# Image loads, sums of the norm and DMA issues moved between engines in a two-layer convolution kernel

## The edit

- Images 2 and 3 come in eighths of sixteen rows (256 KB each): four beside each of strips 2 and 3, and two beside each of strips 4 to 7. Their partial sums are taken as the rows arrive.
- The sums of image 1 in layer 0 are joined by a matmul, like those of image 0. The six other exchanges through DRAM are issued by SyncE among or behind a strip's stack loads; GpSimd issues none.
- A group's spectra loads are issued in four successive steps, one band each, where two of the bands shared a step.
- Four of a strip's twelve thirds are issued by ScalarE, one in each of the steps 1 to 4 of the strip before.
- Layer 1's scales, some norms, sums and splits stand at other steps, and the layers' sums are aggregated later.

Diff (declarations of semaphores and the whole-image loads are left out):

```diff
+THIRDS_BY_ACT = {1: THIRDS[0:1], 2: THIRDS[1:2], 3: THIRDS[2:3], 4: THIRDS[3:4]}
...
-STATS = [(0, 0), (0, 1), (1, 0), (0, 2), (1, 1), (0, 3), (1, 2), (1, 3)]
-
-GATHER = {1: 8, 2: 36, 3: 40, 4: 68, 5: 72, 6: 100, 7: 132}
-READ, AGGREGATE = 1, 4
-
-SUMMING = {1: range(8), 2: (17, 19, 21, 25, 27, 29, 33, 35), 3: (49, 51, 53, 57, 59, 61, 65, 67)}
-
+STATS = [(0, 0), (0, 1), (0, 2), (1, 0), (0, 3), (1, 1), (1, 2), (1, 3)]
+
+JOINED = 2
+
+
+EXCHANGE = {4: 2, 5: 3, 8: 4, 9: 5, 13: 6, 17: 7}
+
+ROWS_BESIDE = {2: {n: (2, n) for n in range(4)}, 3: {n: (2, 4 + n) for n in range(4)}}
+ROWS_BESIDE.update({4 + k: {1: (3, 2 * k), 3: (3, 2 * k + 1)} for k in range(4)})
+
+SUMMING = {1: (0, 4, 5, 7, 9, 10, 11, 12), 2: (17, 19, 20, 21, 24, 25, 27, 28), 3: (33, 35, 41, 43, 49, 52, 57, 60)}
+AGGREGATING = {1: 13, 2: 36, 3: 44, 4: 68, 5: 76, 6: 108, 7: 140}
...
-        def staged(i, parts_of_a_strip):
+        def staged(i, parts_of_a_strip, first):
 
 
             strip, at = (2, i) if i < TPS - 1 else ((i + 1) // TPS + 2, (i + 1) % TPS)
-            return strip, [parts_of_a_strip[at]] if at in parts_of_a_strip and strip < ALL else []
+            table = first if strip == 2 else parts_of_a_strip
+            return strip, [table[at]] if at in table and strip < ALL else []
...
         def load_strip(eng, strip):
 
             need(eng, s_s, (strip - 1) * TPS)
-            for k in (0, 1, 3):
+            for n, k in enumerate((0, 1, 3)):
                 _, (_, dx, _) = GROUPS[k]
                 eng.wait_ge(s_xh, splits(strip, ORDER.index(dx)))
                 for load in PAIRS_HI:
                     if load[0] == k:
                         load_pair(eng, strip, load, s_stk[strip % 2][0])
+                load_rows(eng, strip, n)
             eng.wait_ge(s_xl, splits(strip, ORDER.index(1)))
             for load in PAIRS_LO:
                 load_pair(eng, strip, load, s_stk[strip % 2][0])
+            load_rows(eng, strip, 3)
+            event = EXCHANGE.get(strip, 0)
+            if event and STATS[event][0] == 1:
+                send(eng, event)
             eng.wait_ge(s_xl, splits(strip, ORDER.index(-1)))
             for load in THIRDS:
-                load_third(eng, strip, load, s_stk[strip % 2][1])
+                if load not in sum(THIRDS_BY_ACT.values(), []):
+                    load_third(eng, strip, load, s_stk[strip % 2][1])
+            if event:
+                if STATS[event][0] == 0:
+                    send(eng, event)
+                gather(eng, event)
+
+        def load_rows(sp, strip, n):
+
+            if n in ROWS_BESIDE.get(strip, {}):
+                b, part = ROWS_BESIDE[strip][n]
+                rows = H // (2 * STRIPS)
+                sp.dma_start(x[:, b, rows * part:rows * part + rows, :].rearrange("p r w -> p (r w)"),
+                             x_in[:, b * IW + rows * BW * part:b * IW + rows * BW * (part + 1)]).then_inc(s_rows[strip], 16)
+
+        def send(sp, e):
+            l, b = STATS[e]
+            sp.wait_ge(s_st, e + 1 - JOINED)
+            sp.dma_start(sums[e], st[l][:, :, :].rearrange("p a b -> p (a b)")).then_inc(s_sent, 16)
+
+        def gather(sp, e):
+            sp.wait_ge(s_sent, 16 * (e + 1 - JOINED))
+            sp.wait_ge(s_mv, e)
+            for q in range(Q):
+                sp.dma_start(gathered[C * q:C * q + C, :, :],
+                             sums[e].rearrange("(q c) n -> c q n", q=Q)).then_inc(s_gathered, 16)
 
         def count(loads, kind):
 
...
@@ -354,22 +394,29 @@
             return {1: 0, 2: 3, 3: 5}[h] if h < 4 else GROUP * h - 8
 
         def loads_at(h, q):
-            return {2: (3, 3, 4, 4), 3: (6, 6, 7, 8)}[h][q] if h < 4 else GROUP * h - 7 + (0, 0, 1, 2)[q]
+            return {2: (3, 4, 4, 5), 3: (6, 7, 7, 8)}[h][q] if h < 4 else GROUP * h - 7 + q
...
+        def strip_stacked(eng, strip):
+
+            by_act = len(sum(THIRDS_BY_ACT.values(), []))
+            times = (strip + 1) // 2
+            eng.wait_ge(s_stk[strip % 2][0], times * 16 * len(PAIRS_HI + PAIRS_LO))
+            eng.wait_ge(s_stk[strip % 2][1], times * 16 * (len(THIRDS) - by_act))
+            eng.wait_ge(s_act_thirds[strip % 2], times * 16 * by_act)
+
         def strip_loaded(eng, strip):
 
-            for kind in range(2):
-                if strip == 0:
+            if strip == 0:
+                for kind in range(2):
                     for by, loads in enumerate(FIRST_LOADS[1]):
                         eng.wait_ge(s_first[1][by][kind], count(loads, kind))
-                else:
-                    eng.wait_ge(s_stk[strip % 2][kind],
-                                (strip + 1) // 2 * count((PAIRS_HI, PAIRS_LO, THIRDS), kind))
+            else:
+                strip_stacked(eng, strip)
 
         def load_row(eng, h, q, k, loaded):
...
@@ -440,9 +480,13 @@
                 pe.wait_ge(s_spread, l + 1)
                 mm(everywhere, ones[:, :], spread[:, l, :], start=True, stop=True).then_inc(s_top, 1)
 
-            pe.wait_ge(s_apart, 1)
-            mm(ps_o[:, 0:Q * 2 * STRIPS * 6], same, apart[:, :, :].rearrange("p q n -> p (q n)"),
-               start=True, stop=True).then_inc(s_joined, 1)
+            def join(e):
+
+                pe.wait_ge(s_apart, e + 1)
+                mm(ps_o[:, 0:Q * 2 * STRIPS * 6], same, apart[:, :, :].rearrange("p q n -> p (q n)"),
+                   start=True, stop=True).then_inc(s_joined, 1)
+
+            join(0)
             weights(0, turned[0], folded[0])
             spread_out(0, everywhere[0])
             pe.wait_ge(s_waves, 16)
@@ -523,8 +567,8 @@
                 if strip == 0:
                     for by, loads in enumerate(FIRST_LOADS[tile // (TPS // 2)]):
                         need(pe, s_first[tile // (TPS // 2)][by][kind], count(loads, kind))
-                else:
-                    pe.wait_ge(s_stk[strip % 2][kind], (strip + 1) // 2 * count((PAIRS_HI, PAIRS_LO, THIRDS), kind))
+                elif kind == 0:
+                    strip_stacked(pe, strip)
 
             def begins(tile):
                 return tile % TPS == 0 or tile == TPS // 2
@@ -538,10 +582,6 @@
                     pe.wait_ge(s_taps, TAPS * (layer(i) + 1))
 
             for i in steps():
-                if i == 3:
-                    weights(1, turned[1], folded[1])
-                if i == 4:
-                    spread_out(1, everywhere[1])
                 if i > 0 and live(i, 0):
                     need(pe, s_f, i - 1)
                     conv_begins(i)
@@ -554,11 +594,22 @@
                         t = nc.tensor.transpose(ps_ft[0:HID, q * 128:(q + 1) * 128],
                                                 g[:, k, HID * q:HID * (q + 1)], id32)
                     t.then_inc(s_ftp, 1)
+
+                if i == 7:
+                    pe.wait_ge(s_res, 1)
+                    weights(1, turned[1], folded[1])
+                if i == 8:
+                    spread_out(1, everywhere[1])
+                if i == 13:
+                    pe.wait_ge(s_res, 2)
+                    join(1)
                 if live(i, -6) and i % OUT == 2:
                     tile = i - 6
                     k = tile % (2 * OUT)
-                    if tile == 0:
+                    if tile == OUT:
                         pe.wait_ge(s_weff, LAYERS)
+                    if tile == 2 * OUT:
+                        pe.wait_ge(s_mv, JOINED)
                     need(pe, s_ft, tile + OUT)
                     need(pe, s_res, tile // OUT)
                     for q in range(Q):
@@ -729,12 +780,19 @@
                 if i < 0:
                     for dx in (ORDER[0:1], ORDER[1:])[i + LEAD]:
                         hi_part(1, dx)
-                strip, mine = staged(i, {1: 1, 3: 3, 5: 5})
+                strip, mine = staged(i, {1: 1, 3: 3, 5: 5}, {2: 1, 3: 3, 5: 5})
                 if i >= 0:
                     for part in mine:
                         hi_part(strip, ORDER[part // 2])
 
-                if i == 38:
+                strip = i // TPS + 1
+                if i >= 0 and i % TPS in THIRDS_BY_ACT and strip < ALL:
+                    act.wait_ge(s_xl, splits(strip, ORDER.index(-1)))
+                    need(act, s_s, (strip - 1) * TPS)
+                    for load in THIRDS_BY_ACT[i % TPS]:
+                        load_third(act, strip, load, s_act_thirds[strip % 2])
+
+                if i == 37:
                     hi_of_projection(1)
                 if i == 46:
                     hi_of_taps(1)
@@ -746,18 +804,6 @@
             nc.gpsimd.memset(power[:, :], -0.5).then_inc(s_power, 1)
             pool.wait_ge(s_power, 1)
             nc.gpsimd.memset(edge[1][:, :, :, :], 0.0).then_inc(s_cleared, 1)
-
-            def send(e):
-                l, b = STATS[e]
-                pool.wait_ge(s_st, e)
-                pool.dma_start(sums[e], st[l][:, :, :].rearrange("p a b -> p (a b)")).then_inc(s_sent, 16)
-
-            def gather(e):
-                pool.wait_ge(s_sent, 16 * e)
```

(80 more changed lines are left out.)

## The computation

```python
def _forward(x, W_in, W_dw, fft_weight, W_out):      # P = 8, HID = 85, DIM = 32
    B, C, H, W = x.shape
    xm = jnp.einsum('bchw,oc->bohw', x, W_in)
    x_spatial, x_freq, x_gate = jnp.split(xm, 3, axis=1)
    out_spatial = jax.lax.conv_general_dilated(x_spatial, W_dw, window_strides=(1, 1), padding='SAME',
                                               dimension_numbers=('NCHW', 'OIHW', 'NCHW'), feature_group_count=HID)
    h, w = (H // P, W // P)
    xp = x_freq.reshape(B, HID, h, P, w, P).transpose(0, 1, 2, 4, 3, 5)
    xf = jnp.fft.rfft2(xp)
    xf = xf * fft_weight
    xi = jnp.fft.irfft2(xf, s=(P, P))
    out_freq = xi.transpose(0, 1, 2, 4, 3, 5).reshape(B, HID, H, W)
    x_fused = jax.nn.gelu(x_gate, approximate=False) * (out_spatial + out_freq)
    return jnp.einsum('bchw,oc->bohw', x_fused, W_out)

def _gn(v, G=32, eps=1e-05):                         # 32 groups of one channel each
    B_, C_, H_, W_ = v.shape
    g = v.reshape(B_, G, C_ // G, H_, W_)
    m = jnp.mean(g, axis=(2, 3, 4), keepdims=True)
    s = jnp.var(g, axis=(2, 3, 4), keepdims=True)
    return ((g - m) / jnp.sqrt(s + eps)).reshape(v.shape)

# x: (4, 32, 128, 128) float32
x = x + _L0_conv_ref(_gn(x), L0_conv_W_in, L0_conv_W_dw, L0_conv_fft_weight, L0_conv_W_out)
x = x + _L1_conv_ref(_gn(x), L1_conv_W_in, L1_conv_W_dw, L1_conv_fft_weight, L1_conv_W_out)
return x
```

## Where the time went without the edit

| | |
|---|---|
| median of 3 runs | 798.68 us (793.3 to 799.22) |
| time of the profiled execution | 797.65 us |
| its span | 795.9 us |
| TensorE matmul busy | 726.7 us (91%), 12322 matmuls |
| VectorE / ScalarE busy | 542.6 us (68%) / 565.7 us (71%) |
| GpSimd busy | 646.2 us (81%) |
| mean granted TensorE clock | 0.984 of full speed |
| mean DMA rate | 177 GB/s, 140.70 MB moved |

### One profiled run, no edit

How to read it: one execution, slowest core, us unless ns; L and a number is a source line. 1 busy time by engine, 2 the same in 40 slices (tenths; PEclk the granted TensorE clock), 3 DMA queues, 4 the chain that set the end, 5 groups by cost and what they waited for, 6 DMA issues and landing times.

```text
span 795.9 us, 32072 instructions
## 1 busy us (share of the span) xinstructions
PE 726.7 (91%) x12322; PEld 619.2 (78%) x12322; DVE 542.6 (68%) x956; ACT 565.7 (71%) x1087; POOL 646.2 (81%) x1106
## 2 busy tenths in 40 slices
PE   2596999988999889998999999999999999999987
PEld 1485888867888778887888788888888988887875
DVE  7695777778777767776766676576666666666533
ACT  2674677766777668887787777777777777776754
POOL 2986888799887999889888898788797887877861
PEclk9688999999999999999999999999999999999999
DMA  7569667974577746667666667777777776778641
GB/s 296 155 172 246 158 148 190 257 178 124 141 175 168 176 122 158 170 167 187 164 160 164 162 176 188 196 188 204 190 188 197 176 201 174 199 195 204 177 124 54
DMA packets 91041, 140.70 MB, mean 177 GB/s; under 512 B 28514, under 2 KB 31322, under 8 KB 90506
## 3 DMA queue, kind: packets, MB, share of 16 engines
q1 hardware_dynamic: 64006, 110.78, 53.7%
q0 software_dynamic: 26496, 27.61, 14.2%
q10 hardware_dynamic: 388, 0.27, 0.1%
HBM read 10.91 MB, written 8.56 MB: 24 GB/s over the span
## 4 chain that ended last, share of the span: by engine, by line
PE 45%; SPq 18%; issue 10%; POOL 9%; DMA 8%; DVE 8%; ACT 2%; POOLq 0%; DVEq 0%; ACTq 0%
PE ps_s L499 18%; SPq L295 9%; PE ps_ft L554 8%; SPq L301 7%; POOL xs L378 5%; PE ps_o L565 5%; PE ps_g L505 3%; POOL yl L798 3%; PE ps_s L605 3%; PE ps_z L588 2%; DMA stack<-parts 2%; PE ps_s L603 2%; DMA sums<-st 2%; PE ps_xt L467 2%; DMA xs<-xf 2%
## 5 line engine op out<-in xcount | busy, mean ns | idle before, releaser
L499 PE MATMUL ps_s<-cw,stack 128*128 128x85 f16 (+1 forms) x7168 | 407.9, 203 | 12.2 <-DMA stack<-parts 10.1
L378 POOL DMA_DIRECT2D xs<-xf x757 | 383.4, 512 | 9.0 <-issue 7.2
L499 PEld LDWEIGHTS ps_s<-cw,stack 128*128 128x128 f16 (+1 forms) x7168 | 352.1, 99 | 40.7 <-issue 11.5
L798 POOL TENSOR_TENSOR yl<-y,yh 128x340 f16<-128x340 f32 x256 | 220.5, 864 | 105.7 <-ACT yh L726 103.2
L726 ACT ACTIVATE yh<-y 128x340 f16<-128x340 f32 x256 | 124.6, 487 | 158.7 <-DVE y L1068 129.7
L1068 DVE TENSOR_TENSOR y<-ps_z,weff 128x340 f32<-128x340 f32 x256 | 129.7, 507 | 155.6 <-PE ps_z L588 141.0
L981 DVE TENSOR_TENSOR parts<-xn,parts 128x1024 f16<-128x1024 f32 (+2 forms) x99 | 122.1, 1235 | 63.8 <-ACT parts L656 63.4
L554 PE MATMUL ps_ft<-squares_sb,g 128*85 128x128 f32 x1024 | 163.6, 283 | 1.2 <-ACT turned_results L714 1.2
L719 ACT ACTIVATE g<-ps_g,gsc 128x340 f32<-128x340 f32 x256 | 136.9, 535 | 29.9 <-PE ps_g L505 29.4
L714 ACT ACTIVATE turned_results<-ps_ft 85x512 f32<-85x512 f32 x256 | 148.0, 578 | 12.2 <-PE ps_ft L554 11.8
L1049 DVE TENSOR_TENSOR g<-ps_s,g 128x340 f32<-128x340 f32 x256 | 128.5, 502 | 12.9 <-PE ps_s L605 11.1
(11 more groups left out here) (110 smaller groups left out, 569.3 us busy)
## 6 DMA issues: line engine op xcount, KB each, us to landing
stack<-parts SPq DMA_DIRECT2D x496, 130.0 KB, 3.5
xs<-xf POOLq DMA_DIRECT2D x757, 32.0 KB, 2.6
out_y<-yo SPq DMA_DIRECT2D x16, 512.0 KB, 3.1
stack<-parts SPq DMA_DIRECT2D x124, 65.0 KB, 2.6
stack<-parts SPq DMA_DIRECT2D x124, 64.5 KB, 2.4
stack<-parts SPq DMA_DIRECT2D x124, 64.0 KB, 2.4
x<-in_x SPq DMA_DIRECT2D x3, 2048.0 KB, 11.3
x<-in_x SPq DMA_DIRECT2D x4, 512.0 KB, 5.8
```

What stands on the lines that cost most here:

```text
L378: eng.dma_start(xs[C * k:C * k + C, h % HELD, q, :], xf[C * q:C * q + C, h % 2, SPECTRA[k], :]).then_inc(loaded, 16)
L499: mm(ps_s[i % 2][:, HID * q:HID * (q + 1)], pixels(kind, i, q, dy, rows), w[0:rows, m, :], start=(q == 0 and m == 0), stop=False)
L798: nc.gpsimd.tensor_tensor(yl[:, k, :], y32[:, k, :], yh[:, k, :], ALU.subtract).then_inc(s_yl, 1)
```

## Timing with the edit

New time over old: 0.971, so faster.

| | before | after |
|---|---|---|
| median | 798.95 us (4 runs) | 775.24 us (774.68 to 776.16, 4 runs) |
| ratio | | 0.971, 95% interval 0.9668 to 0.9752 |
| span of the profiled execution | 795.9 us | 773.4 us |
| VectorE's product of tile 0 starts at | 41.94 us | 40.60 us |
| of tile 128 (layer 1 begins) | 431.28 us | 416.12 us |

The change takes 23.7 us off the median, by the ratio 20 to 27 us; the forecast was 788 us with a range of 778 to 799. The product of a tile is VectorE's multiplication by the gate (`g`); its start serves as the tile's clock. The fill is the time before tile 0. By the last three rows of the table the fill gave 1.3 us, layer 0 13.8 (389.34 to 375.52) and layer 1 7.3 (357.11 to 349.82).

What follows compares the result with a forecast made beforehand. The prediction took TensorE's pace to bound the kernel outside the fill. Its terms, 5 + 4 + 3 + 1 + 2 - 4 = 11 us, turned 798.7 into 788 us, with a range of 778 to 799.

Steps and rivals of the forecast that it cites:

- the term for SyncE's relief: Stack loads at the strips: fewer issues for SyncE bring stacks sooner, of 10.1 us TensorE waits for them; 2 us gained.
- the term for the spread spectra loads: GpSimd's spectra loads: spreading breaks up bursts of six issues, 3 us ahead of one subtraction; 1 us gained.
- The bound, and the losses of layer 0: Outside the fill TensorE sets the pace; four stretches of layer 0 with exchanges or image loads lose 22 us.
- issues on ScalarE, -3 us: ScalarE, four times a strip: 0.6 us of added issue each, an estimated cost of 3 us over the run.
- Tiles of 3.3 us: ScalarE's worst tiles: the added issues make them about 3.3 us long against 2.9.
- The six exchanges: Later exchanges moved from GpSimd to SyncE: 4 us gained in 260 to 300 us, 3 us in 140 to 220.
- Image 1's exchange and image 2's load, +5 us: At 72 us: joining sums by matmul removes the exchange, eighths remove the burst that slowed it; 5 us gained.
- Image loads in eighths over the whole run, part of the 5 us: Image 2's load near 72 us: eighths take away the burst that slowed the exchange; counted within the 5 us.
- The prediction's way to the other side: ScalarE's 124 issues delay transposed-tile copies and SyncE's wait makes a stack late: 18 us cost, 805 us; slower 0.07.

## Afterwards

### Why the prediction was wrong: the term for SyncE's relief was about five times too small, and the term for the spread spectra loads had the wrong sign

The main cause of the 23.7 us is that DMA issues left engines whose issuing held TensorE up, above all four of twelve thirds moved from SyncE to ScalarE. That part alone, put on the kernel before, took 9.3 us off (ratio 0.9883, interval 0.9836 to 0.9929), and TensorE's waits for stacks fell from 10.1 to 0.4 us. Taken out of the changed kernel it cost 14 us by the ratio (0.9881 against 0.971) and 17 by bare time (792.61 against 775.24 us). Moving six exchanges of sums from GpSimd to SyncE is the second: put back, they cost 8 us by the ratio (0.9808) and 10 by bare time (785.19).

- **The bound, and the losses of layer 0.** The prediction held that TensorE sets the pace and that exchanges and image loads cost 22 us in four stretches of layer 0. The stretches did recover, from 216, 611, 620 and 583 matmuls to 299, 655, 665 and 665. One of them was misread: that of 180 to 220 us holds no image load, and of an exchange only its last issue, at 179.80 us. And layer 1 was taken as undisturbed, on one window with TensorE busy for 59.27 of 60 us. There a strip took SyncE 28 issues of 0.75 us and a store, 21.1 us of issues alone, and two of three strips looked at began 22.4 to 22.5 us apart where TensorE needs 21.95. Layer 1 gave 7.3 us, of which the prediction had nothing under that name.
- **Stacks sooner, +2 us; issues on ScalarE, -3 us.** This is the step that failed: a net cost of 1 us was forecast, and the part is worth 9.3 us by itself. The row with the price was at hand: TensorE waited 10.1 us for stacks before, and the part alone gives back about that much. The prediction took a fifth of it without a reason from the trace; it counted on SyncE's 77.8 us of idle time as room. That idle time lies at the strips' starts, where SyncE may not yet write the stack, so it does not help the last load of a strip.
- **Why it is worth more inside the change.** With all thirds on SyncE the otherwise changed kernel waits 20.8 us for stacks, twice the 10.1 of the kernel before. The difference lies in layer 0 (11.5 us against 2.9; layer 1 has 9.3 against 7.2), where SyncE then also carries the image rows and five of the six exchanges. The thirds on ScalarE pay for the room that those take.
- **ScalarE's cost.** Tiles of 3.3 us were feared. No run measured the issues on ScalarE apart from SyncE's relief, but they cannot cost much: nine of fifteen strips of layer 1 take TensorE's 21.94 or 21.95 us with them in place. Here is the changed kernel's ScalarE in a tile with an issue and no split, and in the next one, with an issue and a split (`parts`; start, length, and in brackets the idle time before):

```profile
509.64 0.49 ACT L777 ACTIVATE yh<-y 128x340 f16<-128x340 f32 x1 [0.39 <-DVE y L1120]
509.70 0.51 ACTq L311 DMA_DIRECT2D stack<-parts  x1
510.32 0.59 ACT L765 ACTIVATE turned_results<-ps_ft 85x512 f32<-85x512 f32 x1 [0.19 <-issue]
...
512.51 0.52 ACTq L311 DMA_DIRECT2D stack<-parts  x1
512.79 1.04 ACT L707 ACTIVATE parts<-xn 128x1024 f16<-128x1024 f32 x1
```

  The first issue of 0.51 us runs while the activation ahead of it still finishes, and 0.19 us of it shows; the second runs beside the activations and none of it shows. Over the run ScalarE idles 10.0 us in this way ahead of its copies `turned_results`. TensorE's wait for them ahead of its transposes was 1.2 us before and 0.8 after.
- **The six exchanges.** Counted at 4 us for the pair near 270 us and 3 for 140 to 220 us; the two later ones were left out. The six on SyncE are worth 8 to 10 us together: in the kernel with them back on GpSimd, TensorE's waits for spectra and `yl` grow by 6.1 and 2.4 us. Mechanism right, and the size nearly.
- **Image 1's exchange and image 2's load, +5 us.** The prediction had the spectra loads queued behind the store of the sums, and TensorE's wait of 4.5 us as what came of it. In the kernel before, TensorE's and GpSimd's rows of that place say otherwise:

```profile
76.39 0.47 PE L588 MATMUL ps_z<-pw,xs 96*128 96x85 f16 x4 [4.53 <-DMA xs<-xf]
```

```profile
68.62 2.95 POOL L378 DMA_DIRECT2D xs<-xf  x6
...
76.96 2.22 POOL L759 DMA_DIRECT2D gathered<-sums  x4 [4.53 <-DMA sums<-st]
```

  The spectrum was there at 76.39 us, while GpSimd still waited on the store until 76.96, so its load was out by 71.57 us and late in landing. With the join kept and images 2 and 3 loaded by 2 MB each, no exchange is near, and the wait is still there (first the chain of waits, then TensorE's row):

```profile
66.21 0.98 POOL xs L425 x2
67.19 8.15 DMA xs<-xf
```

```profile
75.39 0.33 PE L643 MATMUL ps_z<-pw,xs 96*128 96x85 f16 x4 [3.06 <-DMA xs<-xf]
```

  A load beside the 2 MB took 8.15 us to land. The product of tile 10 follows that of tile 9 by 8.96 us before, 7.35 with the 2 MB loads and 4.12 in the changed kernel, so the eighths took most of this wait away, and the join less. The strip of tiles 8 to 15 took 30.89 us before, 27.65 with the 2 MB loads and 24.12 in the changed kernel, so there the eighths have about half of the gain. Much of it was given back around that place, since tile 32 comes only 1.4 us sooner than before in one trace of the change and 4.3 us in another.
- **Image loads in eighths over the whole run, part of the 5 us.** With 2 MB loads again the ratio is 0.971, that of the change; by bare time that kernel is 4 us slower (779.14 against 775.24 us). The runs leave anything between the two.
- **Spread spectra loads, +1 us.** Wrong sign. With the loads of two bands in one step again the changed kernel took 767.87 us (ratio 0.9579, interval 0.9545 to 0.9613), 5 to 10 us less. Spreading them moved the last band's load one step later, so that late landings reached TensorE: 5.9 and 3.8 us of waits for spectra behind the fill in two traces of the change, none with the loads paired. One load landed in 7.2 us and held TensorE up for 1.95 us. The bursts that the spreading broke up delayed nobody once GpSimd had no exchanges: TensorE waits 0.7 us for `yl` with them and 0.6 without.

The prediction's way to the other side has a slip of the sum, 18 us on top of 788 being 806 and not 805; nothing hangs on it.

The Trainium skill, "DMA: Bandwidth & Descriptors", section "Issuing engines are not separate DMA queues", says that starting DMAs from several engines saves only the sequencer's time to initiate them, which it calls usually small relative to the DMA. The first half agrees: a 130 KB stack load took 3.5 us to land before and 3.6 after, thirds of 65 KB from ScalarE landed in 3.8 us where SyncE's had 2.6 before, and only SyncE's issues got fewer. The second half holds for one load (0.75 us of issue against 3.5) and not for a strip, where 28 issues in a row made 21 us, nearly as long as the matmuls they feed. The Trainium skill, "Perfetto Trace Analysis", section "What 'DMA-bound' means", lists an issuing engine whose track is solid DMA slices as a bound of its own. This trace agrees: SyncE's track in layer 1 before has 1.2 to 1.3 us of gaps in a strip of 22.4 us.

What stays open: the parts undone one at a time give 14 + 8 - 10 + 0 = 12 us of 23.7 by the ratios, and 17 + 10 - 7 + 4 = 24 us by bare times. So what was not undone alone (image 1's join, the moved norms, sums and scales) and how the parts lean on each other may hold half of the gain or next to nothing; the runs do not divide it.

### What to carry to other kernels

Add up the issue times of each DMA-issuing engine over one period of the loop and set the sum, plus one landing, beside the period of the busiest engine. Here 21.1 us of issues beside 21.95 us of matmuls made a second bound, and the issuer's waits at the period's start were not slack. A wait total such as "10.1 us for stacks" is the first estimate of what removing its cause gives; a smaller figure needs a reason from the trace. When issues are spread to smooth a burst, look at when the last one now goes out and whether a slow landing from there still meets its deadline.

### What was not expected of the hardware

An issue on ScalarE's queue took 0.51 us and overlapped the running activation, so that 0.19 us of it delayed the next one; on SyncE a stack load costs 0.7 to 0.8 us of issue in layer 1. A load of 32 KB took 2.8 us to land in the median, 8.15 us beside a load of 2 MB, and 7.20 us beside the stack loads and two eighths of 256 KB, although the image's bytes had been cut to avoid such a landing.
